# A fused decoder block on eight cores: where the CoPE attention's relu terms, digits, anchors and half sums are worked

**Profile.** The page is one execution under the profiler, slowest core; times in us unless marked ns, Lnnn a source line. Parts: engine busy times, 40 slices in busy tenths (PEclk is TensorE's granted clock), DMA queues, the critical chain, the costliest instruction groups (busy, mean ns, idle before and its releaser), DMA issues. The chain is left out here.

```text
span 2702.1 us, 35672 instructions; the slowest of 8 cores (2682.9 to 2702.1 us)
## 1 busy us (share of the span) xinstructions
PE 2350.5 (87%) x12144; PEld 1689.1 (63%) x12144; DVE 1802.8 (67%) x3146; ACT 1207.1 (45%) x2046; POOL 1502.2 (56%) x1323
## 2 busy tenths in 40 slices
PE   8777999996827989999999999999999999999854
PEld 3553555543506777777777777777777777777621
DVE  2235444433336877888888788788788888888634
ACT  0332333331124645556556555565566556646310
POOL 0002344320026866878777777787687777877422
PEclk9897999997958989999999899999999999989876
DMA  7432211213312222222222222222222222222051
GB/s 193 99 86 91 57 47 55 57 28 97 93 42 58 53 47 47 62 55 50 42 65 50 53 49 55 56 53 45 52 59 58 48 48 63 52 46 47 9 143 63
DMA packets 491651, 166.98 MB, mean 62 GB/s; under 512 B 417730, under 2 KB 447170, under 8 KB 491470
## 3 DMA queue, kind: packets, MB, share of 16 engines
q1 hardware_dynamic: 473038, 162.60, 25.9%
q10 hardware_dynamic: 18432, 2.11, 0.5%
HBM read 117.14 MB, written 47.45 MB: 61 GB/s over the span
## 5 line engine op out<-in xcount | busy, mean ns | idle before, releaser
L1551 POOL TENSOR_TENSOR c_total<-c_total,c_over 128x384 f32<-128x384 f32 (+3 forms) x896 | 815.9, 911 | 234.7 <-DVE c_over L1454 123.1
L1302 ACT ACTIVATE c_over<-c_place,c_thresholds 128x384 f32<-128x384 f32 (+4 forms) x1024 | 550.1, 605 | 311.3 <-PE c_scoreps L1182 292.8
L1155 PEld LDWEIGHTS c_pickps<-c_table,c_hot 128*128 128x128 f32 x4096 | 492.6, 195 | 116.9 <-issue 67.6
L1155 PE MATMUL c_pickps<-c_table,c_hot 128*128 128x112 f32 x4096 | 500.3, 278 | 44.2 <-DVE c_hot L1420 23.6
L1541 POOL TENSOR_TENSOR c_place<-c_place 128x1024 f32<-128x1024 f32 (+1 forms) x128 | 269.7, 2127 | 181.8 <-DVE c_place L1414 181.8
L1454 DVE TENSOR_TENSOR c_over<-c_over,c_pickps 128x384 f32<-128x384 f32 (+3 forms) x896 | 341.1, 450 | 0.0
L1531 POOL TENSOR_TENSOR c_place<-c_place 128x512 f32<-128x512 f32 x192 | 253.9, 1322 | 49.3 <-ACT c_place L1285 30.6
L1217 PEld LDWEIGHTS c_softps<-c_v,c_probs 128*128 128x128 f32 x2048 | 269.9, 207 | 9.8 <-issue 1.4
L1217 PE MATMUL c_softps<-c_v,c_probs 128*128 128x33 f32 x2048 | 262.5, 285 | 0.7 <-ACT c_o L1317 0.7
L676 ACT ACTIVATE a_probs<-a_turnedps 128x1024 f32<-128x1024 f32 x128 | 131.1, 1024 | 283.2 <-PE a_turnedps L570 283.2
L1429 DVE COPY_PREDICATED c_pickps<-c_upper,c_pickps 128x256 f32<-128x256 uint32 (+1 forms) x256 | 199.5, 824 | 85.6 <-PE c_pickps L1155 85.6
(11 more groups left out here) (213 smaller groups left out, 3377.2 us busy)
## 6 DMA issues: line engine op xcount, KB each, us to landing
c_digits<-t_digits SPq DMA_DIRECT2D x128, 256.0 KB
t_tables<-c_tablesb SPq DMA_DIRECT2D x64, 256.0 KB, 4.2
c_table<-t_tables SPq DMA_DIRECT2D x256, 56.0 KB, 6.1
a_q<-t_qa SPq DMA_DIRECT2D x16, 512.0 KB
a_k<-t_ka SPq DMA_DIRECT2D x16, 512.0 KB
c_q<-t_qb SPq DMA_DIRECT2D x64, 128.0 KB
c_k<-t_kb SPq DMA_DIRECT2D x32, 256.0 KB
t_kb<-m_out SPq DMA_DIRECT2D x16, 256.0 KB, 3.8
```

Of the source, the lines that this page charges most:

```text
L1155: mm = nc.tensor.matmul(pick_ps[:, h // 4, r * 8:(r + 1) * 8, 0:WIDTH], hot[t % 2][:, h, :], table[s][:, t * 16 + h, :, :], start=True, st ...
L1302: nc.scalar.activation(over[x][:, at:at + keys, :], place[s][:, key:key + keys, t * QT:(t + 1) * QT], ACT.Relu, scale=sign, bias=threshold ...
L1551: nc.gpsimd.tensor_tensor(a, a, b, ALU.add).then_inc(s_add, 1)
```

**Old kernel.**

| what | value |
|---|---|
| time, median of 3 runs | 2769.18 us (2704.57 to 2773.18) |
| the profiled execution's own time | 2703.79 us |
| its span, slowest core (all: 2682.9 to 2702.1) | 2702.1 us |
| TensorE matmul busy | 2350.5 us (87%) |
| VectorE busy | 1802.8 us (67%) |
| GpSimd busy | 1502.2 us (56%) |
| ScalarE busy | 1207.1 us (45%) |
| granted TensorE clock, mean of the eight cores | 0.906 to 0.913 |

**Task.**

```python
def cope(query, attn_logits, pos_emb):
    npos_max = pos_emb.shape[-1]
    gates = jax.nn.sigmoid(attn_logits)
    pos = jnp.flip(jnp.cumsum(jnp.flip(gates, axis=-1), axis=-1), axis=-1)
    pos = jnp.minimum(pos, npos_max - 1)
    pos_ceil = jnp.ceil(pos).astype(jnp.int32)
    pos_floor = jnp.floor(pos).astype(jnp.int32)
    logits_int = jnp.einsum('bhqd,dn->bhqn', query, pos_emb)
    logits_ceil = jnp.take_along_axis(logits_int, pos_ceil, axis=-1)
    logits_floor = jnp.take_along_axis(logits_int, pos_floor, axis=-1)
    w = pos - pos_floor
    return logits_ceil * w + logits_floor * (1.0 - w)
...
logits = jnp.einsum('bhqd,bhkd->bhqk', Q, K) / jnp.sqrt(jnp.asarray(d, Q.dtype))
scores = jax.nn.softmax(logits + cope(Q, logits, pos_emb), axis=-1)
out = jnp.einsum('bhqk,bhkd->bhqd', scores, V)
```

**Modification.** Four things change. (1) ScalarE's eighth relu term waits for TensorE's `add_middle` of the tile before by itself, behind the other seven. (2) The load of tile 3's digits is issued ahead of the loads of q and k. (3) The separate VectorE operation that wrote the anchors is gone: TensorE turns the rounded places themselves, ScalarE subtracts the constant as it copies them out, and they are sent to memory in four transfers, in another order of rows, where it was one. (4) `merge`, by which VectorE adds the second half of `total` to the score, is done in every tile and not in two of four; TensorE's `add_rest` then has one half in every tile.

```diff
@@ -923,13 +923,13 @@
         knots_whole, knots = sb("c_knotswhole", [128, 16, 16]), sb("c_knots", [128, 16, 16], F32R)
         whole_of = knots_whole[:, :, :].rearrange("p a m -> p m a")
         digit_row, digit = sb("c_digitrow", [1, 128]), sb("c_digit", [128, 1])
-        thresholds = sb("c_thresholds", [128, len(BENDS)])
+        thresholds, eights = sb("c_thresholds", [128, len(BENDS)]), sb("c_eights", [128, 1])
         q = [sb(f"c_q{r}", [128, QUAD], F32R) for r in range(3)]
         k = [sb(f"c_k{r}", [128, SEQ], F32R) for r in range(2)]
         v = [sb(f"c_v{s}", [128, 8, D_HEAD + 1]) for s in range(2)]
         place = [sb(f"c_place{s}", [128, 8, QUAD]) for s in range(2)]
         over = [sb(f"c_over{x}", [128, 24, QT]) for x in range(2)]
-        rounded, anchor = sb("c_rounded", [128, QUAD]), sb("c_anchor", [128, QUAD])
+        rounded, offset = sb("c_rounded", [128, QUAD]), sb("c_offset", [128, QUAD])
         upper = [sb(f"c_upper{s}", [128, QUAD]) for s in range(2)]
         anchor_rows = sb("c_anchorrows", [128, QUAD], U8)
         digits = [sb(f"c_digits{x}", [128, 16, 128], U8) for x in range(2)]
@@ -959,8 +959,8 @@
             sem(f"c_s{n}") for n in ("tableps", "gateps", "placeps", "anchorps", "pickps", "early", "scored", "logit", "peakps", "shifted", "pv"))
         s_tablesb, s_gate, s_lift, s_anchorsb, s_over, s_exp, s_norm = (
             sem(f"c_s{n}") for n in ("tablesb", "gate", "lift", "anchorsb", "over", "exp", "norm"))
-        s_edge, s_anchor, s_near, s_hot, s_muxed, s_starthigh, s_start, s_prod, s_peak, s_rowmax, s_rden = (
-            sem(f"c_s{n}") for n in ("edge", "anchor", "near", "hot", "muxed", "starthigh", "start", "prod", "peak", "rowmax", "rden"))
+        s_edge, s_near, s_hot, s_muxed, s_starthigh, s_start, s_prod, s_peak, s_rowmax, s_rden = (
+            sem(f"c_s{n}") for n in ("edge", "near", "hot", "muxed", "starthigh", "start", "prod", "peak", "rowmax", "rden"))
         s_chain, s_placed, s_add, s_merged, s_held = (sem(f"c_s{n}") for n in ("chain", "placed", "add", "merged", "held"))
 
         block = open_block(nc, ctx, sems)
@@ -981,13 +981,6 @@
 
             if count > 0:
                 eng.wait_ge(s, count)
-
-        def merged(n):
-
-            return (n + 1) % 4 < 2
-
-        def merges(n):
-            return sum(merged(m) for m in range(n))
 
         def picked(m, keys=None):
 
@@ -1042,8 +1035,9 @@
             def send_digits(i, s):
 
                 sp.wait_ge(s_anchorsb, i + 1)
-                sp.dma_start(digit_rows[s].rearrange("t p j -> p t j"), anchor_rows[:, :].rearrange("p (t j) -> p t j", t=4))\
-                    .then_inc(s_digitrows, 16)
+                for t in range(4):
+                    sp.dma_start(digit_rows[s, t].rearrange("(l h) j -> h l j", l=8), anchor_rows[:, t * 128:(t + 1) * 128])\
+                        .then_inc(s_digitrows, 16)
 
             def load_hot(i, s, t):
 
@@ -1051,17 +1045,17 @@
                 after(sp, s_hot, 4 * i + t - 1)
                 if t == 0:
                     sp.sem_inc(s_hotfree, 1)
-                    sp.wait_ge(s_digitrows, 16 * (i + 1))
+                    sp.wait_ge(s_digitrows, 64 * (i + 1))
                 src = digit_rows[s, t].rearrange("(l h) j -> l (h j)", l=8).unsqueeze(1).to_broadcast([8, 16, 2048])
                 sp.dma_start(digits[x][:, :, :], src).then_inc(s_hotload[x], 16)
 
             def step(i, s):
                 load_hot(i, s, 2)
+                load_hot(i, s, 3)
                 if i + 2 < QUADS:
                     load_q(i + 2)
                 if s == 0 and i + 2 < QUADS:
                     load_k(i // 2 + 1)
-                load_hot(i, s, 3)
                 if i + 1 < QUADS:
                     load_table(i + 1, 1 - s)
                     send_digits(i + 1, 1 - s)
@@ -1133,10 +1127,9 @@
 
             def turn_anchor(i):
 
-                pe.wait_ge(s_anchor, i + 1)
                 pe.wait_ge(s_edge, 4 * i + 8)
                 for t in range(4):
-                    mm = nc.tensor.transpose(gate_ps[:, t * QT:(t + 1) * QT], anchor[:, t * QT:(t + 1) * QT], ident[:, :])
+                    mm = nc.tensor.transpose(gate_ps[:, t * QT:(t + 1) * QT], rounded[:, t * QT:(t + 1) * QT], ident[:, :])
                 mm.then_inc(s_anchorps, 1)
 
             def pick(n, between):
@@ -1180,17 +1173,14 @@
                 pe.wait_ge(s_prod, PRODUCTS * (n + 1))
                 for half in range(2):
                     mm = nc.tensor.matmul(score_ps[:, 4 * half:4 * half + 4, :], ident[:, :], over[x][:, 16 + 4 * half:20 + 4 * half, :],
-                                          start=False, stop=(merged(n) and half == 1))
+                                          start=False, stop=(half == 1))
                 mm.then_inc(s_early, 1)
 
             def add_rest(n):
 
                 x = n % 2
                 pe.wait_ge(s_add, ADDS * (n + 1))
-                for half in range(1 if merged(n) else 2):
-                    mm = nc.tensor.matmul(score_ps[:, 4 * half:4 * half + 4, :], ident[:, :], total[x][:, 4 * half:4 * half + 4, :],
-                                          start=False, stop=True)
-                mm.then_inc(s_scored, 1)
+                nc.tensor.matmul(score_ps[:, 0:4, :], ident[:, :], total[x][:, 0:4, :], start=False, stop=True).then_inc(s_scored, 1)
 
             def turn_peak(n):
 
@@ -1287,8 +1277,8 @@
             def keep_anchor(i):
 
                 act.wait_ge(s_anchorps, i + 1)
-                after(act, s_digitrows, 16 * i)
-                nc.scalar.activation(anchor_rows[:, :], gate_ps[:, :], ACT.Copy).then_inc(s_anchorsb, 1)
+                after(act, s_digitrows, 64 * i)
+                nc.scalar.activation(anchor_rows[:, :], gate_ps[:, :], ACT.Identity, bias=eights[:, 0:1]).then_inc(s_anchorsb, 1)
 
             def past(n, which):
 
@@ -1334,7 +1324,8 @@
                 if t > 1 and most:
                     keep_table(i + 2, t - 2)
                 if live(n + 1) and not (t < 2 and more):
-                    past(n + 1, range(len(BENDS)))
+                    past(n + 1, range(MIDDLE))
+                    past(n + 1, (MIDDLE,))
                 if t < 2 and more:
                     lift(i + 1, 1 - s, t)
 
@@ -1358,8 +1349,8 @@
             nc.vector.memset(ones[:, :], 1.0).then_inc(s_init, 1)
             nc.vector.memset(knots_whole[:, :, :], 0.0).then_inc(s_init, 1)
             for k, (_, _, _, knot, _, _) in enumerate(BENDS):
-                ins = nc.vector.memset(thresholds[:, k:k + 1], knot)
-            ins.then_inc(s_init, 1)
+                nc.vector.memset(thresholds[:, k:k + 1], knot)
+            nc.vector.memset(eights[:, :], -EIGHTS).then_inc(s_init, 1)
             dve.wait_ge(s_const, 32)
             nc.vector.tensor_copy(ident_r[:, :], ident[:, :])
             nc.vector.tensor_scalar(neg_ident[:, :], ident[:, :], -1.0, None, ALU.mult).then_inc(s_init, 1)
@@ -1399,19 +1390,16 @@
                 dve.wait_ge(s_edge, 4 * i + 6)
                 after(dve, s_anchorps, i)
                 nc.vector.tensor_scalar(rounded[:, :], gate_ps[:, :], 2.0 * NPOS - 6.0, EIGHTS, ALU.min, ALU.add).then_inc(s_edge, 1)
+
+            def near_rest(i, s):
+
                 dve.wait_ge(s_edge, 4 * i + 7)
-                nc.vector.tensor_scalar(anchor[:, :].rearrange("p (t l h) -> p t h l", t=4, l=8),
-                                        rounded[:, :].rearrange("p (t h l) -> p t h l", t=4, l=8), EIGHTS, None, ALU.subtract).then_inc(s_anchor, 1)
-
-            def near_rest(i, s):
-
-                dve.wait_ge(s_anchor, i + 1)
-                nc.vector.scalar_tensor_tensor(out=rounded[:, :], in0=rounded[:, :], scalar=EIGHTS, in1=gate_ps[:, :],
+                nc.vector.scalar_tensor_tensor(out=offset[:, :], in0=rounded[:, :], scalar=EIGHTS, in1=gate_ps[:, :],
                                                op0=ALU.subtract, op1=ALU.subtract).then_inc(s_edge, 1)
                 dve.wait_ge(s_edge, 4 * i + 8)
-                nc.vector.tensor_scalar(upper[s][:, :], rounded[:, :], 0.0, None, ALU.is_le).then_inc(s_edge, 1)
+                nc.vector.tensor_scalar(upper[s][:, :], offset[:, :], 0.0, None, ALU.is_le).then_inc(s_edge, 1)
                 dve.wait_ge(s_edge, 4 * i + 9)
-                nc.vector.scalar_tensor_tensor(out=place[s][:, 4, :], in0=upper[s][:, :], scalar=-4.0, in1=rounded[:, :],
+                nc.vector.scalar_tensor_tensor(out=place[s][:, 4, :], in0=upper[s][:, :], scalar=-4.0, in1=offset[:, :],
                                                op0=ALU.mult, op1=ALU.subtract).then_inc(s_near, 1)
 
             def compare(n, x, count):
@@ -1464,7 +1452,7 @@
 
                 x = n % 2
                 dve.wait_ge(s_scored, n + 1)
-                after(dve, s_merged, merges(n + 1))
+                dve.wait_ge(s_merged, n + 1)
                 nc.vector.tensor_reduce(peak[x][:, :], score_ps[:, :, :].rearrange("p k q -> p q k"), AX.X, ALU.max).then_inc(s_peak, 1)
 
```

(2 more changed lines are left out.)

**Estimate beforehand.** No engine is full in the cross attention; the order of waits within a quad sets the pace. 2703.8 - 70 + 8 + 8 = 2650 us, range 2615 to 2700 us.

**Effect.** Slower: a run takes 2.1% more time than it did.

The changed kernel takes 2760.38 us (median of 4 runs, 2756.81 to 2765.65). The ratio to the kernel before is 1.0207, with a 95% interval from 1.0181 to 1.0233: it is some 56 us slower.

What follows compares the result with a forecast made beforehand.

Steps and rivals of the forecast that it cites:

- the order of loads: Cross attention: tile 3's digits loaded before q and k end VectorE's wait in 15 quads, gaining 62 to 72 us.
- the half sums: Step finishing tile 1: VectorE's half sum waits for the eighth relu's matmuls, peak 0.4 us later; 6 to 12 us lost.
- the digit sends: Each quad: four sends of digits for one add 1.1 us issue, 0.3 us on the path; 10 us.
- the eighth term: ScalarE's relu terms: the later wait lets ScalarE start sooner, but its terms were ready in time; no gain counted.
- The strongest way to a slower kernel: Tile 3's digits stay late from slow transfer; sends 1.1, half sum 0.7 us a quad: 2762 us; over 2% slower 0.04.

**Why the prediction was wrong.**

The kernel was forecast at 2650 us and takes 2760 us. The sum was 2704, less 70 for the order of loads, plus 8 for the half sums, plus 8 for the digit sends. The runs give each term by itself.

**The order of loads: right in its cause, and a little small.** The step said that VectorE's wait for tile 3's digits in the quads that load k would go, with the slower TensorE work behind it, worth 62 to 72 us. Alone it brought the kernel from 2704 to 2625 us, by 79 us, and the waits for digits from 71.4 to 13.6 us. The digits of tile 3 were late because their load was issued behind q and k, not because it was slow.

**The digit sends: the step that failed, and the main cause of the measured outcome.** The changed kernel is slower because its digits reach memory, and come back for tile 0, some 3 us later in every quad: VectorE's compare of them starts 10.2 us after its first select on tile 3 (mean of 23 quads) where it was 7.2 us before, and TensorE waits for it. The prediction counted 1.1 us of extra issue in a quad, 0.3 us of it on the path, 10 us in all. Added to a kernel with the new order of loads and nothing else of the change, the new anchors with their four sends cost 95 us (2625 to 2720 us); with one send and the old anchor operation put back in the changed kernel, it took 90 us less (2760 to 2670 us). That is 3.0 us in each of the 32 quads, ten times the term. Three things were missed:

- The extra issue is 2.06 us, not 1.1: four sends took 2.44 us. I had taken 0.38 us for each, the price of the single send; one of the four takes 0.58 us in the new order of rows (0.43 us in the old).
- There was hardly any slack on that path. With one send and the new order of loads the compare of tile 0's digits came 6.1 us after the send's start in one quad and didn't wait, but in 8 other quads between 1200 and 2400 us it already waited, by up to 1.0 us. Nearly all of what is added there is waiting: 3.11 us in one quad of the changed kernel, 67 us in 22 waits between 1200 and 2400 us. Four sends in the old order of rows, added to the new order of loads, cost 52 us.
- A wait there stops TensorE, and it comes back at a lower clock. Behind a standstill of 4.20 us the granted clock was 0.50, the 1.2 GHz level, and 24 matmuls took 5.46 us; behind a gap of 0.41 us, with the new order of loads alone, they took 2.93 us. The prediction had used just this for the wait that goes, and not for the one that comes.

Of the 95 us, 52 us are the split into four (46 to 79 us by single runs); the other 43 us come with the new order of rows and the new path of the anchors. By the rows the new order of rows is most of them: from the first send's start to that of the load of tile 0's digits it takes 3.72 us where four sends of old rows took 2.90 us, 0.82 us in a quad and 26 us in 32, while ScalarE's dearer copy is 0.09 us a quad. This is an estimate; no run parts the two.

The Trainium skill, "DMA: Bandwidth & Descriptors", in its section on the anatomy of one DMA on the GpSimd path, puts a fixed cost of some 2 us on each transfer, most of it the confirmed write to memory. The queue here is another, but the trace agrees in size: the digit sends landed 1.8 us (median) after issue in before and in after. This delay is not paid four times: the load that needs all four starts 3.72 us (median) after the start of the first, which is 1.28 us after the last was issued (3.72 less 2.44 us), and with one send it starts 1.84 us after the start, 1.46 us after its issue (1.84 less 0.38 us). What adds up is the issue.

**The half sums: the right wait, followed to the wrong place.** The prediction said that tile 1's half sum must wait for the eighth term's matmuls with the rounding behind it, and that this costs 0.4 us a quad by the peak's start, 6 to 12 us in all. Each added by itself to the new order of loads, tile 1's half sum cost 41 us and tile 2's 11 us. The peak's start was the wrong thing to follow. The rounding is what the anchors, and with them tile 0's digits one step later, depend on: with tile 1's half sum the step in which it stands grew by 0.35 us, the next one by 1.37 us. ScalarE's copy of the anchors now waited for the output copy ahead of it, and through it for VectorE, and the send of digits started 0.54 us later behind VectorE's first select on tile 3 (1.46 us where it was 0.92 us). Why tile 2's half sum costs 11 us stays open.

**The eighth term: nothing seen against the zero.** Its later wait was held to be worth nothing, since the terms were ready in time. The two half sums add 52 us when each is run alone, and the kernel with both and the later wait (2670 us, two runs 15 us apart) stands 45 us above the 2625 us of the new order of loads alone. That leaves no cost that shows; it was not run by itself.

The terms from the runs, -79 + 95 + 41 + 11 = +68 us, stand near the measured +56 us; the 12 us between them are not explained, and the terms need not add up. The order of loads was a real gain, and it was covered by lateness of another tile's digits.

The strongest way to a slower kernel that the prediction named comes to 2762 us, 2 us from the measured time. That is luck. It held that tile 3's digits would stay late and nothing be won there, and priced the sends at 1.1 us and the half sum at 0.7 us a quad; the runs show 79 us won there, and 3.0 us and 1.6 us a quad lost (95 and 52 us in 32 quads).

**What to carry to other kernels.**

Before a change adds transfers or moves an operation, follow what it feeds to the wait at its far end, a step later if need be, and ask how much slack is there; a path that just doesn't wait shows next to nothing among a profile's waits (4.6 us here before the four sends), and what is added to it is paid. Price a gap ahead of TensorE with the slow matmuls behind it, on both sides of the sum. When several edits come as one, the good one should be timed alone: here it was worth 3% and was delivered as a loss of 2%.

**What the hardware showed that was not expected.**

A smaller send was dearer to issue than a large one: 128 rows of 128 bytes took 0.58 us of the queue in the new order and 0.43 us in the old, while one transfer of all four tiles, 512 such rows, took 0.38 us.

VectorE's compare, 1.3 us as a rule, took 3.24 us in one quad of the kernel with the new order of loads and the new anchors, where it started 0.18 us after GpSimd's addition to `c_place` of 1024 elements, and 1.35 us in a quad of the kernel with the new order of loads alone, where that addition began after it and GpSimd was at its smaller sums. The changed kernel has such compares too; two of them with the addition that began just before:

```profile
1204.11 2.35 POOL L1529 TENSOR_TENSOR c_place<-c_place 128x1024 f32<-128x1024 f32 x1
1204.49 3.05 DVE L1408 TENSOR_SCALAR c_hot<-c_digits,c_digit 128x2048 f32<-128x2048 uint8 x1 [3.74 <-DMA c_digits<-t_digits]
...
1712.76 2.34 POOL L1529 TENSOR_TENSOR c_place<-c_place 128x1024 f32<-128x1024 f32 x1
1712.79 3.39 DVE L1408 TENSOR_SCALAR c_hot<-c_digits,c_digit 128x2048 f32<-128x2048 uint8 x1 [3.38 <-DMA c_digits<-t_digits]
```

The compare that starts 0.38 us behind the addition takes 3.05 us and the one 0.03 us behind it 3.39 us, and the one of 3.24 us started 0.18 us behind: each ends 3.42 or 3.43 us after the addition's start, as if it did its work only when the addition was nearly over. So a late transfer can also make VectorE's operation behind it longer. The Trainium skill, "SBUF — State Buffer", section "SBUF: two separate sides", describes a port pair shared by VectorE, in some kinds of its operations, and GpSimd: whichever starts first holds it for its whole instruction. That fits these rows, and also the quad of the changed kernel in which the compare began 0.24 us ahead of the addition and took 1.37 us. No run here takes the addition away, so another cause is not ruled out.
